# A Mamba-2 layer with a norm and an FFN on 8 cores: y as channels by tokens instead of tokens by channels

**Profiler page.** The page is one execution under the profiler, slowest core; times in us unless marked ns, Lnnn a source line. Parts: engine busy times, 40 slices in busy tenths (PEclk is TensorE's granted clock), DMA queues, the critical chain, the costliest instruction groups (busy, mean ns, idle before and its releaser), DMA issues.

```text
span 477.9 us, 6550 instructions; the slowest of 8 cores (467.3 to 477.9 us)
## 1 busy us (share of the span) xinstructions
PE 446.3 (93%) x2150; PEld 346.7 (73%) x2150; DVE 345.8 (72%) x501; ACT 303.7 (64%) x497; POOL 363.9 (76%) x256
## 2 busy tenths in 40 slices
PE   2896999999999999999999999999999999899855
PEld 2644767778787878787778878787878777677641
DVE  1495678757986699568965898669956896886661
ACT  4536449657965686658855796568665885756410
POOL 5518445987997889977997899788997799767740
PEclk9999899999999999999999999999999999989996
DMA  7825814364455353354356334445335444222110
GB/s 214 277 85 198 271 65 153 93 240 133 132 156 170 140 172 115 117 201 147 131 151 224 132 132 155 158 151 176 112 128 196 146 127 153 110 88 88 55 56 22
DMA packets 24592, 68.96 MB, mean 144 GB/s; under 512 B 3216, under 2 KB 3744, under 8 KB 23152
## 3 DMA queue, kind: packets, MB, share of 16 engines
q1 hardware_dynamic: 24144, 67.95, 42.9%
q10 hardware_dynamic: 288, 0.52, 0.4%
q0 software_dynamic: 128, 0.09, 0.2%
HBM read 68.22 MB, written 0.33 MB: 143 GB/s over the span
## 4 chain that ended last, share of the span: by engine, by line
POOL 48%; PE 22%; issue 18%; DVE 7%; DMA 2%; ACT 2%; POOLq 0%; SPq 0%; DVEq 0%; ACTq 0%
POOL wcl L1053 15%; POOL wgl L1060 11%; POOL wol L1065 10%; PE bank L330 5%; PE bank L332 5%; PE bank L331 5%; POOL ysv L1082 3%; POOL ysv L1088 3%; DMA rawc<-w_tiles 2%; POOL ysv L1094 2%; PE bank L410 2%; DVE conv L794 2%; POOL hc L1076 1%; DVE sg L936 1%; PE bank L577 1%
## 5 line engine op out<-in xcount | busy, mean ns | idle before, releaser
L794 DVE SCALAR_TENSOR_TENSOR conv<-bank,ctab,conv 128x511 f32<-128x511 f32 (+3 forms) x240 | 169.9, 708 | 64.4 <-ACT conv L619 58.7
L1053 POOL TENSOR_TENSOR wcl<-rawc,wch 128x512 fp32r<-128x512 f32 x81 | 112.3, 1386 | 38.7 <-ACT wch L589 29.9
L330 PE MATMUL bank<-hTh,wch 128*128 128x512 f32 (+1 forms) x324 | 132.2, 408 | 5.4 <-POOL wcl L1053 4.2
L332 PE MATMUL bank<-hTh,wcl 128*128 128x512 f32 (+1 forms) x324 | 124.8, 385 | 0.0
L331 PE MATMUL bank<-hTl,wch 128*128 128x512 f32 (+1 forms) x324 | 124.6, 385 | 0.0
L619 ACT ACTIVATE conv<-bank,ctab 128x512 f32<-128x512 f32 x80 | 59.9, 749 | 71.0 <-PE bank L332 71.0
L1060 POOL TENSOR_TENSOR wgl<-rawg,wgh 128x1024 fp32r<-128x1024 f32 x32 | 76.8, 2403 | 22.8 <-ACT wgh L596 20.6
L1065 POOL TENSOR_TENSOR wol<-rawo,woh 128x1024 fp32r<-128x1024 f32 x30 | 75.7, 2523 | 13.1 <-ACT woh L605 12.0
L330 PEld LDWEIGHTS bank<-hTh,wch 128*128 128x128 f32 x324 | 62.3, 192 | 23.9 <-POOL wcl L1053 10.0
L332 PEld LDWEIGHTS bank<-hTh,wcl 128*128 128x128 f32 x324 | 62.1, 192 | 12.8
L331 PEld LDWEIGHTS bank<-hTl,wch 128*128 128x128 f32 x324 | 62.4, 193 | 12.2 <-issue 1.7
(11 more groups left out here) (133 smaller groups left out, 662.9 us busy)
## 6 DMA issues: line engine op xcount, KB each, us to landing
rawc<-w_tiles SPq DMA_DIRECT2D x81, 256.0 KB, 3.2
rawg<-w_gate SPq DMA_DIRECT2D x32, 512.0 KB, 4.3
rawo<-w_out SPq DMA_DIRECT2D x32, 512.0 KB, 3.6
dec<-cs_scr SPq DMA_DIRECT2D x8, 1024.0 KB, 7.5
dec<-lora_a SPq DMA_DIRECT2D x1, 1024.0 KB, 9.8
ysv<-lora_b SPq DMA_DIRECT2D x1, 1024.0 KB, 12.0
weff<-ffn_w SPq DMA_DIRECT2D x1, 1024.0 KB, 8.4
sg<-x ACTq DMA_DIRECT2D x2, 256.0 KB, 6.4
```

What stands on the lines that cost most here:

```text
L330: nc.tensor.matmul(out_, wh, xh, start=first, stop=False)
L332: return nc.tensor.matmul(out_, wl, xh, start=False, stop=last)
L794: V.scalar_tensor_tensor(out=o, in0=i, scalar=tab(g, w + TAPS - 1 - s), in1=o, op0=ALU.mult, op1=ALU.add).then_inc(done, 1)
L1053: G.tensor_tensor(wcl[:, m % NW].rearrange("p k n -> p (k n)"), rawc[:, m % NRAW, :], wch[:, m % NW].rearrange("p k n -> p (k n)").bitcast ...
```

**Old kernel.**

- time, median of 2 runs: 479.3 us (479.02 to 479.58)
- the profiled execution: 479.82 us, span of its slowest core (core 1) 477.9 us
- spans of the 8 cores: 467.3 to 477.9 us
- mean granted TensorE clock of the cores: 0.982 to 0.998
- PE busy: 446.3 us, 93% of the span
- PE weight loads busy: 346.7 us, 73%
- DVE busy: 345.8 us, 72%
- ACT busy: 303.7 us, 64%
- POOL busy: 363.9 us, 76%
- DMA: 68.96 MB, 144 GB/s on average

**Reference program.**

```python
h = x * rsqrt(mean(x * x) + EPS) * norm_w
proj = einsum('bsd,od->bso', h, in_proj_w)                # gate 8192, hBC 10240, dt 128
hBC = silu(causal_conv(hBC, conv_w, conv_b))              # 4 taps
hid, B, C = split(hBC)                                    # hid: heads x 64; B, C: groups x 128
dt = softplus(dt + dt_bias)
A = -exp(A_log)
D_res = Dp[None, None, :, None] * hid                     # one factor for each head
hc, Ac = hid * dt[..., None], A * dt
A_cs = cumsum(Ac, axis=-1)
L = exp(segsum(Ac))
M = einsum('bcihn,bcjhn->bcijh', Ch, Bh) * L
Y_diag = einsum('bcijh,bcjhp->bcihp', M, hc)              # within the block of 128 tokens
Y_off = einsum('bclhn,bchpn,bhcl->bclhp', Ch, prev_states, exp(A_cs))   # from earlier blocks
y = Y_diag + Y_off + D_res
yg = y * silu(gate)
ygr = yg.reshape(b, s, 8, 1024)
ygr = ygr * rsqrt(mean(ygr * ygr, axis=-1) + EPS)         # mean over the 1024 channels of a group
out = x + einsum('bsd,od->bso', ygr * gnorm_w, out_proj_w)
x = _layernorm(x + out)
x = _layernorm(x + x @ kernel + bias + lora(x))
```

**Modification.** y of a group is now made as channels by tokens from the start. In `from_past` the inputs (`hd`) are the stationary operand, 128 channels at a time, and the coefficients (`gpast`, 128 columns) move: 12 products of 128 columns for each half instead of 3 of 512. In `within` the 64 channels of a head are stationary and the head's decay factors (128 columns) move, where the factors were stationary and 64 columns moved; the heads with even numbers write partitions 0 to 63, those with odd numbers partitions 64 to 127. What has to be turned is now the gate (`turn_gate`), and the product with the gate is made by DVE in the PSUM bank of the turned gate (`apply_gate`), where it was POOL's in SBUF outside of the last group.

The skip term, which POOL made from the turned inputs, is made by ACT from the convolved tile, one Copy with a factor for each channel (`skip`). The growth factor, which was one number for each token and head, now varies along the columns and is read from a tile that two DMAs spread over 64 partitions each (`load_growth`), out of a scratch tensor in memory. The sum of squares now goes over partitions: ACT writes the squares, DVE adds the 8 tiles (`sum_tiles`), TensorE multiplies them by a column of ones (`sum_channels`), DVE adds EPS (`shift_mean`) and POOL takes the root.

```diff
@@ -268,6 +276,16 @@
                 src = cs_scr[g * HPG:(g + 1) * HPG, :].rearrange("h t -> (h t)").unsqueeze(0)
                 sp.dma_start(dec[:, :], src.to_broadcast([P, HPG * P])).then_inc(ld_dec, 16)
+            def load_growth(g):
+                if g == 0:
+                    sp.wait_ge(s_escr, 16)
+                need(sp, zos, 2 * g)
+                src = ecs_scr.rearrange("(g j i) t -> g i j t", j=CT, i=2)
+                for i in range(2):
+                    sp.dma_start(ecsb[i * HD:(i + 1) * HD, :].rearrange("p (j t) -> p j t", j=CT),
+                                 src[g, i].unsqueeze(0).to_broadcast([HD, CT, P])).then_inc(ld_ecs, 16)
             for c in range(0, NC, 2):
                 sp.dma_start(px[:, c, :], x[c]).then_inc(s_win[c], 16)
...
@@ -404,11 +425,14 @@
                 pe.wait_ge(btk, g + 1)
                 if h == 0:
                     need(pe, zos, 2 * (g - 1) + 1)
+                    need(pe, gsum, g)
                 else:
                     need(pe, accs, g)
-                for c in range(PRE):
-                    ins = nc.tensor.matmul(bank[4 + h][:, :], gpast[:, c * P:(c + 1) * P], hd[:, c, hs(h)],
-                                           start=(c == 0), stop=(c == PRE - 1))
+                for j in range(CT // 2):
+                    cols = slice(h * HALF + j * P, h * HALF + (j + 1) * P)
+                    for c in range(PRE):
+                        ins = nc.tensor.matmul(bank[4 + h][:, j * P:(j + 1) * P], hd[:, c, cols],
+                                               gpast[:, c * P:(c + 1) * P], start=(c == 0), stop=(c == PRE - 1))
                 ins.then_inc(yoff, 1)
             def within(g, h):
@@ -421,22 +445,31 @@
                     pe.wait_ge(taps, (g + 1) * NT - 1 + h)
                 for j in range(HH):
                     k = h * HH + j
-                    ins = nc.tensor.matmul(bank[6 + h][:, j * HD:(j + 1) * HD],
-                                           dec[:, k * P:(k + 1) * P], hc[:, k * HD:(k + 1) * HD],
+                    half = slice(j % 2 * HD, (j % 2 + 1) * HD)
+                    ins = nc.tensor.matmul(bank[6 + h][half, j // 2 * P:(j // 2 + 1) * P],
+                                           hc[:, k * HD:(k + 1) * HD], dec[:, k * P:(k + 1) * P],
                                            start=True, stop=True)
                 ins.then_inc(ydiag, 1)
-            def turn_y(g, h, part=0):
-                pe.wait_ge(ygs, 2 * g + h + 1)
+            def turn_gate(g, h, part=0):
+                pe.wait_ge(ys, 2 * g + h + 1)
                 if h == 1 and g < LAST - 1:
                     pe.wait_ge(sgd_b, g + 2)
                 if part == 1:
                     pe.wait_ge(ylo, 2 * g + 1)
                 for j in y_tiles(g, h, part):
                     lo = h * HALF + j * P
-                    ins = nc.tensor.transpose(y_bank(g, h, part)[:, j * P:(j + 1) * P], yv[:, lo:lo + P],
+                    ins = nc.tensor.transpose(y_bank(g, h, part)[:, j * P:(j + 1) * P], sg[:, g % 2, lo:lo + P],
                                               id_sb[:, :])
                 ins.then_inc(yt, 1)
+            def sum_channels(g):
+                pe.wait_ge(red, g + 1)
+                pe.wait_ge(zos, 2 * g + 2)
+                nc.tensor.matmul(bank[4][:, 0:1], sqs[:, :], tmq[:, F_ONE, 0:1], start=True, stop=True
+                                 ).then_inc(gones, 1)
             def project_out(g, p):
...
@@ -459,14 +492,17 @@
                 if slot == 0:
                     within(g, 0)
+                if slot == 2:
+                    turn_gate(g, 0)
                 if slot == 3:
                     from_past(g, 1)
                     within(g, 1)
-                    turn_y(g, 0)
+                if slot == 5:
+                    turn_gate(g, 1)
                 if slot in OUT_USE:
                     project_out(g, OUT_USE.index(slot))
-                if slot == 6:
-                    turn_y(g, 1)
+                if slot == 8:
+                    sum_channels(g)
             def lora_factor(i):
...
@@ -555,13 +589,14 @@
             turn_hidden(LAST, NT - 1)
             within(LAST, 0)
             from_past(LAST, 1)
-            turn_y(LAST, 0)
+            turn_gate(LAST, 0)
             within(LAST, 1)
             project_out(LAST, 0)
             project_out(LAST, 1)
-            turn_y(LAST, 1, 0)
-            turn_y(LAST, 1, 1)
+            turn_gate(LAST, 1, 0)
+            turn_gate(LAST, 1, 1)
             project_out(LAST, 2)
+            sum_channels(LAST)
             project_out(LAST, 3)
...
@@ -654,22 +689,35 @@
                 o = dec[:, h * HH * P:(h + 1) * HH * P]
                 nc.scalar.activation(o, o, ACT.Abs).then_inc(dab, 1)
-            def squares(g, h):
-                act.wait_ge(ygs, 2 * g + h + 1)
-                need(act, rgs, g)
-                nc.scalar.activation(sg[:, g % 2, hs(h)], yv[:, hs(h)], ACT.Square, scale=GC ** -0.5,
-                                     accum_out=ss[:, h:h + 1]).then_inc(sq, 1)
+            def squares(g, h, part=0):
+                act.wait_ge(ygs, 2 * g + h + 1 + part)
+                if y_parts(g, h) > 1:
+                    act.wait_ge(ylo, 2 * g + h + 1 + part)
+                c = y_cols(g, h, part)
+                nc.scalar.activation(sg[:, g % 2, hs(h)][:, c], y_bank(g, h, part)[:, c], ACT.Square,
+                                     scale=GC ** -0.5).then_inc(sq, 1)
             def y_hi(g, h, part=0):
-                act.wait_ge(yt, 2 * g + h + 1 + part)
+                act.wait_ge(ygs, 2 * g + h + 1 + part)
                 need(act, outp, (g - 1) * NPAIR + (h + 1) * NPAIR // 2)
                 for j in y_tiles(g, h, part):
                     i = h * CT // 2 + j
                     ins = nc.scalar.activation(ygh[:, i, :], y_bank(g, h, part)[:, j * P:(j + 1) * P], ACT.Copy,
                                                scale=tab(g, CW + i))
                 ins.then_inc(yhi, 1)
+            def skip(n):
+                g, t = divmod(n, NT)
+                if t < 2:
+                    return
+                j = t - 2
+                act.wait_ge(silu, n + 1)
+                need(act, z2, 2 * (g - 1) + j // (CT // 2) + 1)
+                nc.scalar.activation(ysum[:, j * P:(j + 1) * P], conv[:, n % NCV, OWN:SEQ], ACT.Copy,
+                                     scale=tab(g, CW + CT + j)).then_inc(dhs, 1)
             def own_part(g, slot):
                 if slot in OUT_SPLIT[:-1]:
...
@@ -761,19 +809,23 @@
                         split_gate((g + 1) * KD + GATE_SPLIT.index(t - NT))
                     if g == 0 and t in (2, 3):
                         split_gate(t)
+                    if n > 0:
+                        skip(n - 1)
                     if t == 8 and g < LAST:
                         decay(g, 0)
                         decay(g, 1)
             conv_silu(NTILES - 1)
             act.wait_ge(wo_hi, LAST * NPAIR)
             split_out(LAST * NPAIR)
+            skip(NTILES - 1)
             split_out(LAST * NPAIR + 1)
+            squares(LAST, 0)
             y_hi(LAST, 0)
             split_out(LAST * NPAIR + 2)
-            squares(LAST, 0)
             y_hi(LAST, 1, 0)
             y_hi(LAST, 1, 1)
-            squares(LAST, 1)
+            squares(LAST, 1, 0)
+            squares(LAST, 1, 1)
             act.wait_ge(s_x1T, 1)
             nc.scalar.copy(x1T.rearrange("p k t -> p (k t)"), bank[4][:, :]).then_inc(s_x1c, 1)
...
@@ -835,18 +889,16 @@
             def add_within(g, h):
                 dve.wait_ge(ydiag, 2 * g + h + 1)
-                dve.wait_ge(dhs, 2 * g + h + 1)
+                dve.wait_ge(dhs, g * CT + (h + 1) * CT // 2)
                 V.tensor_tensor(ysum[:, hs(h)], bank[6 + h][:, :], ysum[:, hs(h)], ALU.add
                                 ).then_inc(ys, 1)
             def scale_across(g, h):
                 dve.wait_ge(yoff, 2 * g + h + 1)
-                need(dve, yt, 2 * (g - 1) + h + 1)
-                need(dve, sq, 2 * (g - 1) + h + 1)
+                dve.wait_ge(ld_ecs, 32 * (g + 1))
                 if g == 0:
                     dve.wait_ge(s_ab, 2)
-                V.tensor_tensor(by_head(yv[:, hs(h)]), by_head(bank[4 + h][:, :]), factor(F_ECS, g, h),
-                                ALU.mult).then_inc(zos, 1)
+                V.tensor_tensor(yv[:, hs(h)], bank[4 + h][:, :], ecsb[:, hs(h)], ALU.mult).then_inc(zos, 1)
             def add_parts(g, h):
@@ -854,10 +906,25 @@
                 dve.wait_ge(ys, 2 * g + h + 1)
                 V.tensor_tensor(yv[:, hs(h)], yv[:, hs(h)], ysum[:, hs(h)], ALU.add).then_inc(z2, 1)
-            def apply_gate(g, h):
+            def apply_gate(g, h, part=0):
                 dve.wait_ge(z2, 2 * g + h + 1)
-                dve.wait_ge((sgd_a, sgd_b)[h], g + 1)
-                V.tensor_tensor(yv[:, hs(h)], yv[:, hs(h)], sg[:, g % 2, hs(h)], ALU.mult).then_inc(ygs, 1)
+                dve.wait_ge(yt, 2 * g + h + 1 + part)
```

(99 more changed lines are left out.)

**Effect.** The edit cost 7.5% of the run time.

| | before | after |
|---|---|---|
| time, median | 476.7 us (10 runs) | 513.9 us (11 runs) |
| ratio to before | | 1.0753, 95% interval 1.0716 to 1.079 |
| span of core 0, its granted clock | 467.3 us, 0.995 | 508.5 us, 0.952 |
| spans of the 8 cores | 467.3 to 477.9 us | 504.0 to 516.4 us |
| the loop: from the first to the last group's product of B and C (`turn_b`), core 0 (7 groups) | 358.9 us | 393.7 us |

A forecast was written before the change was run, and what follows sets the result against it. TensorE was taken to bound the loop over the groups, busy 44.85 of 45 us. Sum: 479.3 + 1 (past) - 11 (within) + 2 (ones) - 2 (GpSimd) + 2 (stalls), about 471 us, range 462 to 482.

The forecast's parts named there:

- the product with ones: TensorE, once a group, for the norm: adds some 0.25 us a group, 2 us in all.
- VectorE's sum: Eight sums over 1,024 columns; with about 14 products of 0.69 us about 20 us in all, VectorE staying below TensorE.
- all new stalls: New waits in the whole kernel, entered in the sum as 2 us.
- The rival that was named: Array halves take turns, the narrower form drains the array, gate turn, product, split delay TensorE: 484 us; over 2% slower 0.09.
- The part within the block: `within`, 1.90 us a half: 1.0 to 1.2 if array halves overlap (somewhat over even odds), 11 to 14 us over 16 halves.
- The part from the past: `from_past`, 2.74 us a half: becomes 2.6 to 2.9 us, no gain, up to 1.5 us lost over 16 halves.
- GpSimd: relieved: GpSimd loses the skip term and gate product, 41 us; only its few waits ahead of TensorE shorten, some 2 us.

The follow-up runs named there:

- with the first wait taken away: Changed kernel, but the product with ones reads the previous group's tile sums (two buffers, last group its own), so TensorE need not wait for this group's sum: 495.1 us.

**Why the prediction was wrong.**

**The main cause.** The forecast was 471 us, a gain of 8; the change cost 37 us (476.7 to 513.9 us). Some 29 of them hang on the norm's sum of squares: with that sum left out of the first seven of eight groups the kernel took 484.4 us. (That run also did without the squares themselves, 10 us of ScalarE's work in the kernel before, so it may give the sum a little too much.) The sum, which ScalarE's accumulator had made free of TensorE, now ends in a product with ones on TensorE in slot 8, and that waits for a sum over tiles that VectorE makes in its slot 7, behind the taps of a tile, a hidden tile and the low parts of four tiles. TensorE's program has a fixed order, so it sits 2.71 us in each of the six groups in the loop with everything else it has to do queued behind.

**The clock is a part of this.** Behind these 2.7 us the granted clock is in most groups 0.50, that is 1.2 of 2.4 GHz, for up to 6.6 us, and matmuls of 512 columns start 0.43 instead of 0.23 us apart. With twelve useless products in the gap the clock stayed at 1.00 and the kernel took 502.1 instead of 513.9 us, so 12 of the 37 us are the clock. A pause of 1.35 us just ahead, for ScalarE, left the clock at 1.00. The Trainium skill, "TensorE: Matmul & The Clock Gate", Part 1, says that a gate halves the clock according to how busy the array was, between 1.2 and 2.4 GHz; this trace agrees, with 1.00 before the gap and 0.50 behind it. The idle time alone doesn't settle it, though: on one core two of the six gaps of 2.7 us left the clock at 1.00, and what decides between them stays open.

**The step that failed.** The prediction priced the product with ones at its duration, 0.25 us a group, and VectorE's sum as work of an engine that is "some 80% busy", with 2 us for all new stalls. The product was priced well (0.24 us to the next start at the full clock). The sum took 1.97 us where about 1.3 us had been allowed, but the question was when the operand is ready, not how long the instructions are: TensorE's new waits in the loop came to 24 us, 16.3 of them for the sum, and the clock came on top. VectorE's share even fell, from 72% to 66%. Its slot begins only when TensorE has projected the tile and ScalarE has passed it on. Here ScalarE took a tile over 2 us after TensorE had finished it, as it had stood 1.59 us for VectorE's own product with the gate and had the squares and high parts ahead. The chance given to slower by over 2% was 0.09.

**The rival that was named.** The other side in the prediction was an in-order chain of turned gate, product and split that delays TensorE by over half a us a group, 484 us in all. Such waits exist: 1.35 us a group for ScalarE, which stood in slot 6 for VectorE's product with the gate. Without the norm's sum two waits of 0.9 us were left at 484.4 us, and when ScalarE's part was moved a slot later, one of 1.7 us was left at 483.2 us. That the first run met the rival's 484 us is chance, as it is another kernel. As a direct cost this is the smaller part, 8 us of the 24 us of waits in the loop. But the same chain also holds up the tile that stands ahead of the norm's sum in VectorE's program, and no run kept the sum and moved the chain, so how much of the wait for the sum it makes stays open. The loop of core 0 was still 5 us above the kernel before in the run without the sum: six times 1.8 us of waits less the 7 us that the products won make 4 of them. Its end of the program took 79.6 instead of 72.8 us, and which part of that is the new chain and which the clock stays open.

**The part within the block: right.** The forecast put a half at 1.0 to 1.2 us if the two halves of the array overlap, and it is 1.09 us, down from 1.90. With even heads before odd ones it was 1.58 us and the kernel 7.3 us slower (502.5 against 495.1 us), so 0.5 us of the 0.8 are the overlap and the rest comes with the other form. The Trainium skill, "TensorEngine Tiling (Array Packing)", Key Properties, says that tiles of the array can load weights and multiply in parallel; the trace agrees, with 1.09 against 1.58 us. By the starts of the instructions a half went from 1.74 to 1.02 us, about 11 us over 16 halves, the 11 us of the forecast's sum. The waits ate them.

**The part from the past: a little dearer than forecast.** 24 instructions took 2.87 us where six took 2.74 us, inside the forecast's 2.6 to 2.9 us. By the starts it is 0.1 us more in the first half of a group and 0.2 us in the second, about 2.4 us over 16 halves. The forecast had 1 us in its sum and "up to 1.5 us"; its own 2.9 us would have made 2.6.

**GpSimd: relieved, at no gain that can be seen.** It fell from 363.9 to 308.1 us busy. The forecast gave 2 us for this; ahead of the change TensorE's matmuls had waited 0.5 us for it inside the loop on the slowest core, and 0.6 us with the first wait taken away.

**What to carry to other kernels.**

When a tuned kernel has one full engine with an in-order program, cost a new small instruction on it by the time at which its operand is ready in that slot: follow the chain back through the other engines' programs, whatever their busy shares say. Here a product of 0.24 us cost 2.7 us of waiting. An idle gap of TensorE of 2.7 us can cost more than itself, here up to 3 us again at half clock and nothing behind some of the gaps, so read the granted clock in short stretches behind each gap. And taking away a wait shows its worth only if the next one in the same chain isn't right behind it: with the first wait gone about a half of the 37 us stayed, with the whole chain gone about a fifth.

**What the hardware showed that was not expected.**

VectorE's busy time fell by 3 us although it was given 16 us of sums and some 10 us of products. The subtraction on `dec`, unchanged in code and shape, took 39.2 us before and 20.4 us after, when GpSimd had 56 us less to do:

```profile
L826 DVE TENSOR_TENSOR dec<-dec,tmq 128x1024 f32<-128x1024 f32 x16 | 39.2, 2453 | 1.2 <-DMA dec<-cs_scr 1.2
```

```profile
L880 DVE TENSOR_TENSOR dec<-dec,tmq 128x1024 f32<-128x1024 f32 x16 | 20.4, 1273 | 3.3 <-DMA dec<-cs_scr 3.3
```

The timeline shows where the time went. Before, on core 1, one of those that took 3.4 us began just behind an instruction of GpSimd and ended 1.1 us after that one had ended; GpSimd's next, which reads SBUF as well, took 2.30 us where the mean of its kind is 1.39 us. After, on core 5, the same instruction with GpSimd idle took 1.22 us:

```profile
116.80 2.42 POOL L1060 TENSOR_TENSOR wgl<-rawg,wgh 128x1024 fp32r<-128x1024 f32 x1 [2.76 <-ACT wgh L596]
116.86 3.44 DVE L826 TENSOR_TENSOR dec<-dec,tmq 128x1024 f32<-128x1024 f32 x1
119.16 2.30 POOL L1053 TENSOR_TENSOR wcl<-rawc,wch 128x512 fp32r<-128x512 f32 x1
```

```profile
113.58 1.22 DVE L880 TENSOR_TENSOR dec<-dec,tmq 128x1024 f32<-128x1024 f32 x1
```

Of the sixteen before, seven took 3.4 us, all with GpSimd at work throughout. Of the sixteen after, fifteen took 1.2 us or a little more, twelve of them with GpSimd almost or wholly idle. It looks as if the two engines take turns where both read from SBUF, but no run changed this alone.
